# Rows that carry their own residual, scattered straight to the output, and unread products on TensorE, in a Mamba, Griffin and two-expert-stage kernel

## What was changed

The router scatters the raw row of a token, not the normalized one, with four numbers behind it: its mean, its reciprocal deviation, its probability and its token number (a row is 260 floats). slots_in is filled with zeros in eight pieces during Mamba; nothing is stored behind an expert's last row any more, and the group stage instead makes an index of rows for all 128 partitions, in which places past an expert's last row repeat that row. In the expert phase GpSimd fetches the 128 rows of a tile by indirect DMA twice, once for the products (VectorE normalizes them) and once for the sum; VectorE makes probability x result + row, and GpSimd scatters that by token number, to an array x1 behind the first expert phase and to the kernel's output behind the second. The stage finish and Griffin's gathers go; Griffin loads x1 with plain DMAs. Griffin's weights are loaded in pieces between the first tiles of the first expert phase and scaled by ScalarE in its last unrolled ones. The numbers made from a_param move from Griffin's head into Mamba. The first loads of the kernel are issued in the block ahead of Mamba's own. TensorE gets products of the identity with weights (128 x 512, read by nobody): 3 and 2 at Mamba's end, 5 ahead of each expert phase, and 7, 2 and 3 in Griffin's fill.

```diff
+def keep_busy(pe, n, bank, c, moving):
+    for _ in range(n):
+        pe.matmul(bank[:, :], c["ident"][:, :], moving, start=True, stop=True)
...
+    def start_loop_sems(self, first_loads, more=()):
 
         loop_sems = [*self.loop_sems, *more]
         with self.nc.Block() as block:
             for n, on in enumerate((block.sync, block.scalar, block.vector, block.tensor)):
                 def _(e, n=n):
+                    if n < 2:
+                        first_loads[n](e)
                     for s in loop_sems[n::4]:
                         e.sem_inc(s, START)
...
+        if not direct:
+            v.tensor_copy(now[q][:, :, ID:ID + 1], r["x"][:, bass.ds(2 * s, 2), ID:ID + 1]).then_inc(noted, 1)
...
+    def pool_scatter(g, s, q=0):
+        wait_apart(g, passed_g, rstd_done, after(s + 1))
+        if not direct:
+            wait_apart(g, passed_g, noted, after(s + 1))
         wait_apart(g, passed_g, step_done, at(s, NR))
         for t in range(2):
-            g.indirect_dma_start(slots_in[:, :], bass.IndirectOffsetOnAxis(pos_i[:, t:t + 1], 0), rows(s)[:, t, :],
-                                 None).then_inc(scattered, 16)
...
+        step(v.tensor_tensor(past_last[:, :, 0:E - 1], past[:, :, 0:E - 1], gap[:, 0:E - 1].unsqueeze(1).to_broadcast([P, MAXT, E - 1]), ALU.mult))
+        step(v.tensor_reduce(stop, past_last[:, :, 0:E - 1], AX.X, ALU.add))
         step(v.tensor_tensor(past, past, rep(spare, MAXT), ALU.mult))
         step(v.tensor_reduce(skip, past, AX.X, ALU.add))
+        step(v.tensor_tensor(row, skip, tile, ALU.add))
+        step(v.tensor_scalar(row, row, float(P), c["part"][:, :], ALU.mult, ALU.add))
+        step(v.tensor_scalar(stop, stop, until[:, 0:1], None, ALU.add))
+        step(v.tensor_tensor(rows[:, :], row, stop, ALU.min))
         v.tensor_copy(table[:, :], expert[0:1, :])
         v.tensor_copy(small_i[:, 0:1], ends[0:1, E - 1:E])
         v.tensor_copy(small_i[:, 2:3], last[0:1, :])
-        step(v.tensor_tensor(rows[:, :], skip[0:1, :], tile[0:1, :], ALU.add))
-        step(v.tensor_scalar(small_i[:, 1:2], ends[0:1, E - 1:E], 16.0, float(START), ALU.mult, ALU.add))
-        assert n[0] == NGROUP, n[0]
-    def fill_tails(q, first):
-        q.wait_ge(group_step, NTAILS)
-        for e in range(first, E, 2):
-            tail = q.value_load(tails[0:1, e:e + 1], min_val=e * ROOM * P, max_val=e * ROOM * P + TOKENS)
-            q.dma_start(slots_in[bass.ds(tail, P), :], c["zeros"][:, :]).then_inc(r["tails_zeroed"][tag], 16)
-    return pe_group, dve_group, fill_tails
-def mamba_phase(nc, a, c, w, x, r, slots_in, x_loaded, load_router, load_expert_part, zero_slots, later_loop_sems):
+        step(v.tensor_scalar(small_i[:, 1:2], ends[0:1, E - 1:E], 16.0, None, ALU.mult))
...
-            R["pe"][2](pe, NS - 2)
-            for piece in R["pe"]:
-                piece(pe, NS - 1)
+            R1, R2, R3 = R["pe"]
+            spare = winT[:, 0, 0:512]
+            R3(pe, NS - 2)
+            keep_busy(pe, 3, b[5], c, spare)
+            R1(pe, NS - 1)
+            R2(pe, NS - 1)
+            keep_busy(pe, 2, b[5], c, spare)
+            R3(pe, NS - 1)
...
-            R3(v, NS - 2)
             dve_x(v, NS - 1, 1)
             R0(v, NS - 1)
+            R3(v, NS - 2)
             R["dve_shift"](v, NS - 1)
+            dve_soft(v, 1)
...
+        def sync_loads(sp):
+            for g, (r0, r1) in ((1, (4, 8)), (2, (8, 10)), (0, (0, 4))):
+                sp.dma_start(win_raw[:, r0:r1, :],
+                             a["W_in"][r0 * P:r1 * P, :].rearrange("(r p) d -> p r d", p=P)).then_inc(win_loaded[g], 16)
+            sp.dma_start(win_raw[0:NH, 10, :], a["W_in"][DT0:DPROJ, :]).then_inc(win_loaded[2], 16)
+            sp.dma_start(wout_raw, a["W_out"].rearrange("(r p) i -> p r i", p=P)).then_inc(wout_loaded, 16)
+            load_router(sp)
+            sp.dma_start(r["a_param"][:, :], a["a_param"].rearrange("(k p) -> p k", p=P), allow_slow_non_contiguous=True).then_inc(
+                soft_loaded, 16)
+        def scalar_loads(act):
+            load_x(act, 0)
+            act.dma_start(conv_w[:, :, :], a["conv_w"].rearrange("(r p) w -> p r w", p=P)).then_inc(par_loaded, 16)
+            for dst, src in ((conv_b, "conv_b"), (norm_w, "norm_w")):
+                act.dma_start(dst[:, :], a[src].rearrange("(r p) -> p r", p=P), allow_slow_non_contiguous=True).then_inc(par_loaded, 16)
+            for dst, src in ((dt_bias, "dt_bias"), (neg_a, "A_log"), (d_skip, "Dp")):
+                act.dma_start(dst[:, :], a[src].partition_broadcast(P)).then_inc(par_loaded, 16)
+            for t in range(1, 4):
+                load_x(act, t)
+        m.start_loop_sems((sync_loads, scalar_loads), later_loop_sems)
...
-        def sp_load(sp, s):
-            sp.wait_ge(xT_ps, after(s))
-            row = sp.value_load(rows[0:1, bass.ds(s, 1)], min_val=0, max_val=E * ROOM - 1)
-            sp.dma_start(xin[:, :], slots_in[bass.ds(row * P, P), :]).then_inc(xin_loaded, 16)
         def pe_x(pe, s):
 
-            pe.wait_ge(xin_loaded, after(s * 16 + 16))
+            pe.wait_ge(xs_done, after(s + 1))
             pe.wait_ge(xT_done, after(s))
             for k in range(KD):
-                last = pe.transpose(b[0][:, k * P:(k + 1) * P], xin[:, k * P:(k + 1) * P], ident[:, :])
...
-        def act_down(act, s):
-            act.wait_ge(y_ps, after(s + 1))
-            act.wait_ge(y_stored, after(s * 16))
-            act.activation(yout[:, :], b[4][:, 0:D], ACT.Copy).then_inc(y_done, 1)
-            wait_apart(act, waits_passed_a, y_done, after(s + 1))
-            act.dma_start(slots_out[bass.ds(s * P, P), :], yout[:, :]).then_inc(y_stored, 16)
+            if isinstance(s, int) and 0 <= s - (NT - len(scales)) < len(scales):
+                scales[s - (NT - len(scales))](act)
+        def dve_x(v, s):
+            v.wait_ge(xin_loaded, s * 16 + 16)
+            v.wait_ge(xT_ps, after(s))
+            v.tensor_scalar(xs[:, :], xin[:, 0:D], xin[:, MEAN:MEAN + 1], xin[:, RSTD:RSTD + 1], ALU.subtract,
+                            ALU.mult).then_inc(xs_done, 1)
+            dve_pick(v, s + 1)
+        def dve_pick(v, s):
+            v.tensor_copy(rows_now[0][:, :], rows[:, bass.ds(s, 1)]).then_inc(picked, 1)
+        def dve_pick_again(v, s):
+            v.tensor_copy(rows_now[1][:, :], rows[:, bass.ds(s, 1)]).then_inc(picked_again, 1)
 
         def dve_up(v, s, between=lambda: None):
+            dve_x(v, s + 1)
             v.wait_ge(sg_done, after(s + 1))
-            v.wait_ge(gu_ps, after(2 * s + 2))
+            v.wait_ge(gu_ps, after(s * 2 + 2))
             v.wait_ge(hT_ps, after(s))
             v.tensor_tensor(h[:, :], sg[:, :], b[2][:, :], ALU.mult).then_inc(h_done, 1)
+            between()
             v.wait_ge(hT_ps, after(s + 1))
+            v.wait_ge(y_ps, after(s))
             v.tensor_copy(hT[:, :, :].rearrange("p k t -> p (k t)"), b[3][:, :]).then_inc(hT_done, 1)
+        def dve_down(v, s):
+            v.wait_ge(y_ps, after(s + 1))
+            v.wait_ge(xres_loaded, s * 16 + 16)
+            if not isinstance(s, int) or s:
+                v.wait_ge(y_stored, s * 16)
+            v.tensor_copy(token[:, :], xres[:, ID:ID + 1]).then_inc(y_done, 1)
+            dve_pick_again(v, s + 1)
+            v.scalar_tensor_tensor(out=yout[:, :], in0=b[4][:, 0:D], scalar=xres[:, PROB:PROB + 1], in1=xres[:, 0:D],
+                                   op0=ALU.mult, op1=ALU.add).then_inc(y_done, 1)
+        def pool_load(g, s):
+            g.wait_ge(xs_done, after(s))
+            wait_apart(g, waits_passed_g, picked, after(s + 1))
+            g.indirect_dma_start(xin[:, :], None, slots_in[:, :], bass.IndirectOffsetOnAxis(rows_now[0][:, 0:1], 0)).then_inc(
+                xin_loaded, 16)
+        def pool_load_again(g, s):
+            g.wait_ge(y_done, after(s * 2))
+            wait_apart(g, waits_passed_g, picked_again, after(s + 1))
+            g.indirect_dma_start(xres[:, :], None, slots_in[:, :], bass.IndirectOffsetOnAxis(rows_now[1][:, 0:1], 0)).then_inc(
+                xres_loaded, 16)
+        def pool_store(g, s):
+            wait_apart(g, waits_passed_g, y_done, after(s * 2 + 2))
+            g.indirect_dma_start(dst, bass.IndirectOffsetOnAxis(token[:, 0:1], 0), yout[:, :], None).then_inc(y_stored, 16)
+        def pool_tile(g, s):
+            pool_load(g, s + 2)
+            if isinstance(s, int) and not s:
+                return
+            pool_load_again(g, s)
+            pool_store(g, s - 1)
...
+                keep_busy(pe, 5, b[5], c, w["gate"][:, 0, 0, :])
...
+                g.wait_ge(r["scattered"][rows_from], 32 * NS)
+                pool_load(g, 0)
+                pool_load_again(g, 0)
+                pool_load(g, 1)
                 g.memset(r["cum"][:, :, :], 0.0)
-                if prepare:
-                    prepare(g)
-                if last:
-                    g.wait_ge(loose_step, 6)
```

(112 more changed lines are left out.)

446 lines of the change are left out of this document (185 added, 261 removed).

## What the kernel has to compute

```python
x = x + mamba(_layernorm(x, axis=-1), ...)
x = x + ffn(_layernorm(x, axis=-1), router_w, gate_w, up_w, down_w)
x = x + griffin(_layernorm(x, axis=-1), ...)
x = x + ffn(_layernorm(x, axis=-1), router_w, gate_w, up_w, down_w)
...
def ffn(x, router_w, gate_w, up_w, down_w):      # H, I, E = 256, 512, 8
    route = jax.nn.sigmoid(x @ router_w)
    max_ind = jnp.argmax(route, axis=1)
    max_prob = jnp.take_along_axis(route, max_ind[:, None], axis=1)
    for e in range(num_experts):
        mask = (max_ind == e)[:, None]
        h = jax.nn.silu(x @ gate_w[e]) * (x @ up_w[e])
        out = out + jnp.where(mask, h @ down_w[e], 0.0)
    return out * max_prob
```

## The kernel as it stood

| | before |
|---|---|
| time, median of 3 runs | 916.29 us (916.24 to 918.37) |
| the profiled execution | 918.28 us, span 916.4 us |
| mean granted clock of TensorE in it | 0.896 |
| busy PE, DVE, ACT, POOL | 735.8, 439.8, 373.4, 302.8 us |
| first products of the first expert phase, of Griffin, of the second expert phase | at 320.0, 471.2, 755.8 us |
| last product of the second expert phase ends | at 887.8 us |

### One profiled run, no edit

The page is one execution under the profiler, slowest core; times in us unless marked ns, Lnnn a source line. Parts: engine busy times, 40 slices in busy tenths (PEclk is TensorE's granted clock), DMA queues, the critical chain, the costliest instruction groups (busy, mean ns, idle before and its releaser), DMA issues. The chain is left out here.

```text
span 916.4 us, 12761 instructions
## 1 busy us (share of the span) xinstructions
PE 735.8 (80%) x3168; PEld 542.3 (59%) x3169; DVE 439.8 (48%) x1069; ACT 373.4 (41%) x798; POOL 302.8 (33%) x473
## 2 busy tenths in 40 slices
PE   3688899998986289999735899999998828999970
PEld 3575677676654146666424677878777714666640
DVE  3626777777853312222154667686765341222213
ACT  2466577877751112222123635564455211222210
POOL 2125455775664381000050444345521210000005
PEclk9679899999987589999957999999999968999995
DMA  6690511111110351111110000000000020111115
GB/s 188 200 362 27 187 46 59 57 37 35 46 59 17 117 150 44 46 46 46 40 29 6 12 12 13 24 11 23 22 14 13 7 69 29 42 44 46 46 46 178
DMA packets 42172, 57.14 MB, mean 62 GB/s; under 512 B 6664, under 2 KB 32784, under 8 KB 42128
## 3 DMA queue, kind: packets, MB, share of 16 engines
q1 hardware_dynamic: 25776, 35.35, 11.8%
q0 software_dynamic: 4512, 12.61, 4.6%
q10 hardware_dynamic: 11840, 8.68, 3.0%
HBM read 39.39 MB, written 17.24 MB: 62 GB/s over the span
## 5 line engine op out<-in xcount | busy, mean ns | idle before, releaser
L1432 DVE TENSOR_TENSOR f_h<-f_sg,f_b 128x512 f32<-128x512 f32 x42 | 28.9, 687 | 140.6 <-PE f_b L1391 140.6
L1628 PE MATMUL gb<-g_x1nT,g_up_W 128*128 128x256 f32 x384 | 86.5, 382 | 6.0 <-ACT g_x1nT L1728 6.0
L1391 PE MATMUL f_b<-gate,f_xT 128*128 x168 | 86.0, 636 | 3.3 <-ACT f_xT L1412 2.2
L1406 PE MATMUL f_b<-down,f_hT 128*128 x336 | 79.8, 380 | 2.5 <-DVE f_hT L1434 1.9
L1628 PEld LDWEIGHTS gb<-g_x1nT,g_up_W 128*128 128x128 f32 x384 | 71.7, 190 | 17.0 <-ACT g_x1nT L1728 5.7
L1391 PE MATMUL f_b<-up,f_xT 128*128 x168 | 80.3, 601 | 0.0
L1406 PEld LDWEIGHTS f_b<-down,f_hT 128*128 128x128 f32 x336 | 60.6, 190 | 9.7 <-issue 3.2
L933 DVE SCALAR_TENSOR_TENSOR mb<-xpre,conv_w,mb 128x256 f32<-128x256 f32 x144 | 59.8, 481 | 9.6 <-ACT mb L741 9.5
L2134 POOL DMA_INDIRECT gx<-slots_out,pos_i x16 | 15.2, 953 | 143.5 <-DMA slots_out<-f_y 138.9
L1434 DVE COPY f_hT<-f_b 128x512 f32<-128x512 f32 x42 | 29.0, 692 | 68.0 <-PE f_b L1398 68.0
L1417 ACT ACTIVATE f_sg<-f_b 128x512 f32<-128x512 f32 x42 | 25.1, 597 | 85.1 <-PE f_b L1391 85.1
(11 more groups left out here) (340 smaller groups left out, 1549.3 us busy)
## 6 DMA issues: line engine op xcount, KB each, us to landing
down<-csd SPq DMA_DIRECT2D x16, 512.0 KB, 3.9
f_xin<-slots_in SPq DMA_DIRECT2D x46, 128.0 KB, 2.0
slots_out<-f_y ACTq DMA_DIRECT2D x42, 128.0 KB, 1.7
gate<-in_L_ffn_gate_w_dram SPq DMA_DIRECT2D x1, 4096.0 KB, 14.4
up<-in_L_ffn_up_w_dram SPq DMA_DIRECT2D x1, 4096.0 KB, 15.5
slots_out<-zeros SPq DMA_DIRECT2D x1, 3200.0 KB, 14.1
down<-in_L_ffn_down_w_dram SPq DMA_DIRECT2D x1, 3072.0 KB, 15.7
x<-in_L_attn_a_u_dram ACTq DMA_DIRECT2D x4, 512.0 KB, 6.0
```

Of the source, the lines that this page charges most:

```text
L1391: last = pe.matmul(bank[:, :], xT[:, k, :], w[name][:, bass.ds(ex, 1), k, :].rearrange("p a f -> p (a f)"), start=(k == 0), stop=(k == KD ...
L1406: last = pe.matmul(b[4][:, 0:D], hT[:, k, :], w["down"][:, bass.ds(ex, 1), k, :].rearrange("p a f -> p (a f)"), start=(k == 0), stop=(k == ...
L1432: v.tensor_tensor(h[:, :], sg[:, :], b[2][:, :], ALU.mult).then_inc(h_done, 1)
L1628: last = pe.matmul(up_banks[f % 3][:, half * ST:(half + 1) * ST], w[name][:, k, f * P:(f + 1) * P], x1nT[:, k, :], start=(k == 0), stop=(k ...
```

## A guess before measuring

TensorE was taken to pace the expert phases at 5.92 us a tile, chains of small waits their heads and tails. The terms 23 + 6 + 5 + 7 + 4 - 3 - 1 gave 41 us less: 875 us, range 864 to 890.

## Timing with the edit

Change in run time: -2.7%.

| | before | after |
|---|---|---|
| time, median | 916.26 us (913.77 to 918.37, 4 runs) | 892.74 us (887.67 to 894.21, 4 runs) |
| ratio, 95% interval | | 0.9734 [0.9688, 0.9781] |
| the profiled execution: time, span | 918.28 us, 916.4 us | 891.71 us, 890.0 us |
| mean granted clock of TensorE | 0.896 | 0.928 |

The kernel is faster by 2.7%, 23.5 us by the medians; the forecast was 41 us less. In the page after, the chain still ends in the experts' products, and GpSimd's row transfers are new among the costly groups.

A forecast was written before the change was run, and what follows sets the result against it.

The forecast's parts named there:

- The tail: End of the kernel: 28.6 us after the last product fall to some 5.5, 23 us less.
- Griffin's head and fill: Head, last result to first weight products: 19.9 us to about 14, 6 less; fill with TensorE warm: 5 less.
- Expert heads and Mamba's end: First tiles of both expert phases, TensorE warm: 7 us less; Mamba's end without stores of zeros: 4 us less.
- The start: Start of the kernel: long issues of the first loads hold back the constants, 3 us more.
- Griffin's loads in GpSimd's stream: Expert tiles stretched while GpSimd also issues Griffin's loads: 1 us more.
- The rival of the forecast: Expert loop paced by GpSimd's three indirect transfers, 7.1 us a tile, kernel about 925 us; held unlikely (slower: 0.03).

## Afterwards

### Why the prediction was wrong: the direction held, GpSimd's share of the first expert phase did not

The kernel went from 916.3 to 892.7 us (ratio 0.9734, 0.9688 to 0.9781). The main cause of the gain is that the serial gathers behind the experts are gone. From the last product to the end the profiled executions took 28.6 us before and 9.9 after. With the gathers and their sums left out of the kernel before, and all but one store of the output moved ahead, that stretch fell to 5.5 us and the kernel to 892.3 us (one run) beside 916.7. The second cause is the way from the first expert phase to Griffin's MLP, 55.7 us before and 45.7 after: plain loads of finished rows instead of gathers and joins and, for at most 2.6 us of the 10, a TensorE kept at its upper clock. The forecast of 875 us (range 864 to 890) missed because a large loss in the first expert phase was priced at 1 us.

Step by step, by the profiled executions, of which the one after is 26.4 us shorter:

- **The tail, forecast 23 us less: 18.6.** The mechanism was right and its size off: 5.5 us were expected to stay and 9.9 did. The last product ended at 880.06 us; VectorE then waited for the previous tile's store until 881.86; the last scatter was issued at 883.39 us and its bytes had landed by about 886; SyncE, with all landings seen, was ready to leave the block at 886.4, but the kernel ended only at 890.0. The trace shows who held it: GpSimd's own instruction for leaving the block, behind that scatter, ran from 883.17 to 889.75 us (6.58 us, and within 0.02 of it in the other five profiled executions with this end). In the kernel before GpSimd had left (913.6 us) before the last plain store landed (916.0). With buffers of its own for the last tile the stretch was 9.1 us, since the rows for the sum landed only just before. No run took the leaving itself off the path.
- **Griffin's head and fill, forecast 6 + 5 = 11 us less: 10.0.** Close in sum, but shared out otherwise: up to the first weight products 3.0 us less behind the last product of the experts (20.4 to 17.5), from there 7.0 less (35.3 to 28.2). Without any unread product the same two parts were 15.5 and 32.8 us, 48.3 in sum. So keeping TensorE at its upper clock gave 4.5 in the fill, near the forecast of 5, but cost 2.0 at the head, since the unread products occupied TensorE for 2.5 us past the time at which its first real operand was ready. They gave 2.6 of the 10 at most (the whole stretch was 45.7 to 47.6 us in four executions that have them); the change of the data's way, with fewer steps on VectorE, gave the other 7.4.
- **Expert heads and Mamba's end, forecast 7 + 4 = 11 us less: 10.7.** 3.5 us up to the first gate product, 4.0 and 3.8 us for the two first tiles, less the 0.6 us by which the second head came later. That the zeros held Mamba's end is half of the reading: in the kernel before, GpSimd left that block, behind its last scatter, at 314.0 us, as late as SyncE with the zeros. The block ended sooner also because that last scatter was issued at 306.4 instead of 310.1 us, with the normalized rows and the ranks ahead of it sooner (the last step's ranks at 302.2 instead of 306.1); no run parts the two. But the unread products gave at most about 2 of it: without them VectorE's copy of the first tile's transposed activations came 1.1 us later in the first expert phase, counted from Mamba's seventh step, and 1.0 us later in the second, counted from Griffin's first up product, and the first of these stretches alone differed by 1.5 us between executions that have them. What TensorE gains by its upper clock in the first tile's products it mostly loses by starting them later.
- **The start, forecast 3 us more: nothing in these two executions, and open.** The first product came 3.7 us later (16.53 instead of 12.79 us), behind the constants, but at Mamba's seventh step the kernels stood level (292.6 and 292.8 us). The same point came at 292.6 to 295.9 us in six executions with the new start and at 288.5 and 292.8 in two with the old, a mean of 293.9 and 290.6, so the forecast 3 us may well be there; two executions of the old start are too few to say.
- **Griffin's loads in GpSimd's stream, forecast 1 us more: 14.0.** This is the step that failed. From the second tile on, the first expert phase took 136.0 us instead of 122.0, while the second, with the same loop and no such loads, took 120.8 instead of 121.7. Three row transfers take GpSimd some 3.9 us of a tile's 5.83, and three loads of 0.75 us some 2.3 more, so by these numbers a tile with loads in it is already over its time. One row fetch was issued 3.5 us behind the store ahead of it instead of 1.3, with three loads between, and took 5.8 us to land instead of a median of 3.0; another was issued late because GpSimd stood 3.1 us waiting for the loads to land and then made small products with them. TensorE stopped for 2.7 and 3.4 us, and behind each stop it ran at 1.2 GHz for some microseconds (granted clock 0.66 over ten), eight down products in 3.77 us instead of 1.89. With the same loads issued by SyncE, in the same groups but some microseconds sooner, the whole phase fell from 141.3 to 132.1 us and the kernel to 884.2 us (ratio 0.9609, 0.9558 to 0.966). So 9.3 us of the loss are the price of having them in GpSimd's program; what the earlier start adds to that no run parts. With only the wait for the loads and the small products moved three tiles back, the phase fell by 3.5 us. Of the 6.3 us that stay over the second phase with the loads on SyncE, about 4 lie in tiles beside the loads, where VectorE waited up to 4.5 us at a time for a store of results to land, and 2.0 in one tile whose fetch stood behind the small products. Spread to one large weight a tile the rest stayed, at 7.2 us. That the 4 us are late landings is read from the waits; no run left the loads out.

The Trainium skill, "DMA: Bandwidth & Descriptors", section "SWDGE vs HWDGE vs iDMA", says that transfers issued by GpSimd share a single queue, while those of SyncE feed other queues of the same DMA engines, which take turns between queues. By that rule fetches should no longer stand behind loads that SyncE issues, and still share the engines with them. The sharing shows: with the large weights on SyncE the slowest fetch still took 5.9 us to land, against 5.8 on one queue, and VectorE's waits for stores rose from 4.8 to 25.5 us. Standing behind shows only for two small loads, with 6.0 us for the fetch behind them on GpSimd's queue and 3.4 for the next fetch with them on SyncE, one instance each. That VectorE's waits for fetches fell from 20.9 to 8.0 us is at the large weights the earlier issue, not the queue.

The Trainium skill, "TensorE: Matmul & The Clock Gate", Part 1, says that an idle TensorE falls from 2.4 to 1.2 GHz; the two stops with the slow products behind them agree, and in the run with the loads on SyncE no stop of the phase was longer than 1.3 us and no slow product followed.

The rival of the forecast, an expert loop paced by GpSimd's three transfers at 7.1 us a tile, did not come about: at rest a tile takes 5.83 us, so one store and two fetches a tile fit beside TensorE's work. What I missed is that they fit with little to spare. The interval of 5.83 instead of 5.92 us was not forecast either; from the second tile of the second phase on it shows as 0.9 us less (1.3 at most in the other runs), in part since the second tile took 6.3 us instead of 6.0. Why TensorE's products go a little faster in the new loop stays open.

### What to carry to other kernels

When a prefetch moves into an engine's in-order stream, count what else that stream must issue or wait for in each turn, and give bulk loads and the waits for them to another engine; a late fetch costs the stop and then the clock behind it. Unread products pay only while TensorE has nothing else: count them so that they end when the first real operand is ready, since each one past that moment delays it. Here they held Griffin's first product back by 2.5 us, and all of them together gave 2.7 us, not clear of the noise. Before an end with serial gathers is replaced, price the new end by its whole chain, the previous store and the time that each engine needs to leave the block included.

### What the runs showed of the hardware that I had not expected

- The lower clock came after short stops: 2.7 us idle and the next eight down products took 3.77 us (granted clock 0.50); 2.0 us idle in the run without unread products, and the granted clock stayed at 1.00.
- Large loads delayed row transfers from either engine's queue (a fetch took 5.8 us at most with the loads on GpSimd and 5.9 with them on SyncE), and spreading the loads did not lower the sum: the phase took 132.1 us with three loads a tile and 132.9 with one large one.
- An indirect scatter as GpSimd's last work here delayed the end of the block beyond its landing: it landed at 886.1 us, and GpSimd's instruction for leaving lasted until 889.75, the span until 890.0. With a plain store of SyncE at the end of the kernel before, the span ended 2.6 us after that store was issued (913.8 to 916.4).
